# A lower-half split moved between a GpSimd engine's additions, in the third layer of a four-layer conditional network

## The chip, the cores and the metric

The kernel runs on one core of a Trainium2 chip. The metric is device time in microseconds (us) of one execution. Five engines run beside each other and meet at semaphores: TensorE (PE, matmuls; PEld is its weight load), VectorE (DVE), ScalarE (ACT), GpSimd (POOL) and SyncE (SP, which starts the transfers).

## The reference, cut to what matters

Sixty-four sequences of 64 tokens with 256 features go through four residual layers. The change is in the third, in which each sequence picks one of eight experts:

```
def _L2_cond_ref(x, opcode_onehot, W_up, b_up, W_gate, b_gate, W_down, b_down):
    expert = jnp.argmax(opcode_onehot, axis=-1)
    ...
    up   = jnp.einsum('bsd,bhd->bsh', x, wu) + bu[:, None, :]      # h = 512
    gate = jnp.einsum('bsd,bhd->bsh', x, wg) + bg[:, None, :]
    hidden = jax.nn.silu(up) * gate
    return jnp.einsum('bsh,bdh->bsd', hidden, wd) + bd[:, None, :]

x = x + _L0_cond_ref(x, cond_8, ...)      # base matrix and low-rank experts
x = x + _L1_cond_ref(x, cond_8, ...)      # shared and top-2 experts, gelu
x = x + _L2_cond_ref(x, cond_8, ...)      # top-1 expert, silu
x = x + _L3_cond_ref(x, cond_8, ...)      # masked mixed matrix
```

All is float32. The kernel gets this precision from three matmuls for each product: both operands are split into a high part (a rounded copy) and a low part (what the copy left out), and low x high, high x low and high x high are summed.

## The kernel before, in words

Everything stays transposed in on-chip memory: `acc` holds the running x, features on the partitions, one slice for each sequence. The third layer is `mlp(..., layer=2)`. Sequences are sorted by expert into **blocks** of four (`BLK = 4`), padded to 22 blocks (`N_TOP1`). A loop iteration `it` does two blocks, `u = 0` and `u = 1`, so block b = 2*it + u, and each block has two steps `s` of 256 hidden features (`spb = 2`). No scheduler is at work: each engine's list of instructions is written out by hand, and the waits on semaphores are in the code. For a block b the engines do this:

- **POOL, `fetch(b)`** copies the block's four sequences out of `acc` into a buffer `xa`, four instructions on line 1437 (the sequence numbers come from a table, so each copy has a register load ahead of it). `xa` is one buffer: fetch(b) first waits for x_lo(b-1) (`s_xg`), and for all additions of block b-3 (`s_add`).
- **ACT, `x_hi(b)`** (line 1597) rounds `xa` into the upper half of `xg`. ACT does it in block b-1, right behind the activations (line 1625) of that block's first step, and ahead of the splits of weights (`split_gu`, line 1584, and `split_dn`, line 1591) and of the rounding of the step's hidden values (line 1638).
- **POOL, `x_lo(b)`** (line 1445) subtracts the rounded copy from `xa` and writes the lower half of `xg`. `xg` has two buffers, by u.
- **PE, `project`** (matmuls `bank<-xg,whl`) waits for x_lo(b) at the block's first step, and then does 24 matmuls a step; `down` (matmuls `bank<-ahl,whl`) does 12. The order on PE is project(b,0), down(b-1,1), project(b,1), down(b,0), project(b+1,0): 72 matmuls a block.
- **DVE** makes in a step the product of the two projections (line 1715), the low part of the gate and up weights (line 1656), of the hidden values (line 1724, for which `down` waits) and of the down weights (line 1662). In the first step of block b it then makes `output(b-1)` (line 1680), which weighs the finished block b-1 into the one buffer `y_b`, once all four additions of block b-2 have read the values before (`s_add`).
- **POOL, `add(b)`** adds `y_b` to `acc`, four instructions on line 1470, once output(b) is done (`s_y`).

`routed2` strings POOL's parts of one block together. In the code before, a pass for block b is x_lo(b), fetch(b+1), add(b-2). The first pass (blocks 2 and 3) and the last (20 and 21) are written out, those between stand in a loop.

The weights of each step come in by a transfer from SP into four buffers; the wait for x_lo is here:

```
if s % spb == 0:
    pe.wait_ge(s_xg, per_xg * (it * 2 + u + 1))
pe.wait_ge(s_wlo, t + 1)
```

Of the kernel before, what the change touches and what calls it, by code (L numbers as in the profile page):

```python
# [22 lines left out]
BLK = 4  # L23
# [77 lines left out]
def wait(eng, sem, value):  # L101

    if not isinstance(value, int) or value > 0:
        eng.wait_ge(sem, value)
# [1206 lines left out]
def mlp(nc, sem, mem, banks, d, layer, s_raws, ahead, parts_of, before):  # L1311
# [69 lines left out]
    def by_batch(ap):  # L1381
        return ap.rearrange("p k (b t) -> p b k t", b=BLK)
# [46 lines left out]
    def gpsimd(pool):  # L1429
        def fetch(b, added):  # L1430


            wait(pool, s_xg, b)
            wait(pool, s_add, BLK * added)
            for j in range(BLK):
                batch = pool.value_load(bslot[0:1, ds(b * BLK + j, 1)], min_val=0, max_val=NB - 1)
                pool.tensor_copy(mem["xa"][:, j * KD * TOK:(j + 1) * KD * TOK],
                                 acc[:, ds(batch, 1), :, :].rearrange("p b k t -> p (b k t)"))\
                    .then_inc(s_xa, 1)

        def x_lo(b, u):

            pool.wait_ge(s_xahi, b + 1)
            pool.wait_ge(s_xa, BLK * (b + 1))
            pool.tensor_tensor(by_batch(xg[:, u, KD:, :]), xa, by_batch(xg[:, u, 0:KD, :].bitcast(F32)),  # L1445
                               ALU.subtract).then_inc(s_xg, 1)

        def gather(it, u):

            b = it * 2 + u  # L1450
            if not (isinstance(it, int) and it == 0):
                wait(pool, s_up, spb * (b - 1))
            for j in range(BLK):
                batch = pool.value_load(bslot[0:1, ds(b * BLK + j, 1)],
                                        min_val=0, max_val=NB - 1)
                pool.tensor_copy(xg[:, u, :, j * TOK:(j + 1) * TOK],
                                 xhl[:, ds(batch, 1), :, :].rearrange("p b k t -> p (b k) t"))\
                    .then_inc(s_xg, 1)

        def add(it, u):  # L1460

            b = it * 2 + u
            slot0 = b * BLK
            pool.wait_ge(s_y, b + 1)
            for j in range(BLK):
                batch = pool.value_load(bslot[0:1, ds(slot0 + j, 1)], min_val=0, max_val=NB - 1)
                a = acc[:, ds(batch, 1), :, :].rearrange("p b k t -> p (b k t)")

                wait(pool, s_add, slot0 + j)
                pool.tensor_tensor(a, a, y[:, j * KD * TOK:(j + 1) * KD * TOK], ALU.add).then_inc(s_add, 1)  # L1470

        def routed(i):
            for u in range(2):
                gather(i, u)
                add(i - 1, u)

        def routed2(i, last):
            for u in range(2):
                b = 2 * i + u
                x_lo(b, u)  # L1480
                if not (last and u == 1):
                    fetch(b + 1, b - 2)
                add(i - 1, u)

        if layer == 1:
            with pool.Fori(1, n_it) as i:
                routed(i)
        else:
            fetch(0, 0)
            x_lo(0, 0)  # L1490
            fetch(1, 0)
            x_lo(1, 1)
            fetch(2, 0)
            routed2(1, False)
            with pool.Fori(2, n_it - 1) as i:
                routed2(i, False)
            routed2(n_it - 1, True)
        for u in range(2):
            add(n_it - 1, u)
# [152 lines left out]
    def vector(dve):  # L1652
# [90 lines left out]
        if layer == 1:  # L1743
            next_lo(*next_split[1], 1)
            next_lo(*next_split[2], 2)

    return Stage(sync, gpsimd, tensor, scalar, vector)


# [233 lines left out]
```

## Time and profile before

| | |
|---|---|
| median of 3 runs | 1231.69 us (1230.74 to 1233.67) |
| the profiled execution | 1233.43 us, of which the span of the profile is 1231.7 us |
| busy share: PE, DVE, ACT, POOL | 97%, 72%, 58%, 37% |
| POOL, busy tenths in slices 31 to 40 of 40 | 3 5 6 6 7 6 7 2 2 2 |
| granted TensorE clock, whole span | 0.992 of full speed |
| third layer, from its first `x_lo` to its last | 942.4 to 1131.5 us |

The span is the time from the first instruction to the last; the execution's own time lies 1.7 us above it. A matmul's end is modelled, so PE looks busy nearly always, and what it loses is read from the start times of matmuls that follow each other. A slice is 30.8 us.

### The profile page before, as it was taken

Reading aid. Unit: us, or ns where it says so; the run is one execution under the profiler, and the core shown is the slowest. Engines: PE = TensorE matmul, PEld = TensorE weight load, DVE = VectorE, ACT = ScalarE, POOL = GpSimd, SP = SyncE. Lnnn points to the kernel's source line nnn. Section 1 sums busy time; section 2 is a strip of 40 time slices with the busy share of each in tenths; the row PEclk is TensorE's granted clock in tenths of the full one; section 3 lists DMA queues with packets and bytes.
Section 4 is the critical chain, followed back from the end, with each engine's and each line's share of the span. In section 5 each row is a group of like instructions: output and inputs, shape, how many; then the busy total and the mean of one; then the engine's idle time right before and its main releaser. Section 6 shows DMA issues by size and latency. Waiting matters only on the chain. (4 is left out here: it accounts for less than half of the span.)

```text
span 1231.7 us, 27265 instructions
## 1 busy us (share of the span) xinstructions
PE 1197.1 (97%) x8180; PEld 1054.4 (86%) x8180; DVE 890.6 (72%) x1352; ACT 709.1 (58%) x1185; POOL 451.9 (37%) x716
## 2 busy tenths in 40 slices
PE   7889999999999999999999999999998999999898
PEld 7778888888888888888888888899998999999787
DVE  7956676767777766776677677777776888887575
ACT  4345555555555555555555555666666777766353
POOL 5541132223213233332343333233223566767222
PEclk9899999999999999999999999999998999999999
DMA  5132444444444444444444444566682555453122
GB/s 147 66 129 103 163 169 149 142 156 162 160 163 169 160 141 157 155 158 162 168 168 140 157 149 155 167 215 218 211 241 79 185 189 168 175 179 103 28 54 66
DMA packets 57139, 185.48 MB, mean 151 GB/s; under 512 B 6368, under 2 KB 29152, under 8 KB 57056
## 3 DMA queue, kind: packets, MB, share of 16 engines
q1 hardware_dynamic: 57056, 184.45, 44.7%
q8 instruction: 43, 0.70, 0.2%
q14 instruction: 40, 0.33, 0.1%
HBM read 177.09 MB, written 7.34 MB: 150 GB/s over the span
## 5 line engine op out<-in xcount | busy, mean ns | idle before, releaser
L735 PE MATMUL bank<-xg,whl 128*128 128x256 f32 (+1 forms) x736 | 222.6, 303 | 3.8 <-POOL xg L1445 3.6
L737 PE MATMUL bank<-xg,whl 128*128 128x256 f32 (+1 forms) x736 | 221.1, 300 | 0.0
L736 PE MATMUL bank<-xg,whl 128*128 128x256 f32 (+1 forms) x736 | 221.0, 300 | 0.0
L735 PE MATMUL bank<-ahl,whl 128*128 128x256 f32 (+1 forms) x608 | 207.8, 342 | 8.5 <-DVE ahl L518 5.7
L957 POOL TENSOR_TENSOR acc<-acc,y 128x128 f32 x168 | 105.3, 627 | 274.6 <-DVE y L1265 201.8
L737 PE MATMUL bank<-ahl,whl 128*128 128x256 f32 (+1 forms) x608 | 202.4, 333 | 0.0
L736 PE MATMUL bank<-ahl,whl 128*128 128x256 f32 (+1 forms) x608 | 201.9, 332 | 0.0
L1137 ACT ACTIVATE ahl<-bank 128x512 fp32r<-128x512 f32 x136 | 81.6, 600 | 156.7 <-DVE bank L1218 156.7
L1218 DVE TENSOR_TENSOR bank<-bank,gel 128x512 f32<-128x512 f32 x136 | 94.9, 698 | 77.2 <-ACT gel L1131 38.8
L735 PEld LDWEIGHTS bank<-xg,whl 128*128 128x128 f32 x736 | 138.6, 188 | 12.2 <-issue 5.9
L736 PEld LDWEIGHTS bank<-xg,whl 128*128 128x128 f32 x736 | 138.7, 189 | 5.9
L737 PEld LDWEIGHTS bank<-xg,whl 128*128 128x128 f32 x736 | 138.7, 188 | 5.7
L735 PE MATMUL bank<-xhl,whl 128*128 (+2 forms) x352 | 131.2, 373 | 5.6 <-DVE xhl L483 3.0
L736 PE MATMUL bank<-xhl,whl 128*128 (+2 forms) x352 | 130.5, 371 | 0.0
L737 PE MATMUL bank<-xhl,whl 128*128 (+2 forms) x352 | 130.4, 371 | 0.0
L735 PEld LDWEIGHTS bank<-ahl,whl 128*128 128x128 f32 x608 | 115.0, 189 | 16.7 <-DVE ahl L518 6.6
L1223 DVE TENSOR_TENSOR ahl<-bank,ahl 128x512 fp32r<-128x512 f32 x136 | 93.5, 687 | 45.3 <-ACT ahl L1137 45.3
L737 PEld LDWEIGHTS bank<-ahl,whl 128*128 128x128 f32 x608 | 114.9, 189 | 11.4
L1470 POOL TENSOR_TENSOR acc<-acc,y_b 128x128 f32 x120 | 86.4, 720 | 95.5 <-DVE y_b L1678 55.8
L736 PEld LDWEIGHTS bank<-ahl,whl 128*128 128x128 f32 x608 | 115.1, 189 | 6.4
L1131 ACT ACTIVATE gel<-bank 128x512 f32<-128x512 f32 x136 | 81.6, 600 | 58.8 <-PE bank L737 55.1
L1656 DVE TENSOR_TENSOR whl<-raw,whl 128x1024 fp32r<-128x1024 f32 x73 | 91.5, 1253 | 18.8 <-ACT whl L1584 18.5
(192 smaller groups left out, 2782.6 us busy)
## 6 DMA issues: line engine op xcount, KB each, us to landing
raw<-in_w SPq DMA_DIRECT2D x208, 768.0 KB, 4.4
acc<-in_x SPq DMA_DIRECT2D x8, 512.0 KB, 3.7
parts<-w_parts SPq DMA_DIRECT2D x16, 256.0 KB, 5.5
out<-gel SPq DMA_DIRECT2D x24, 128.0 KB, 2.4
stage<-in_weight SPq DMA_DIRECT2D x16, 128.0 KB, 3.8
stage<-in_mask SPq DMA_DIRECT2D x16, 128.0 KB, 4.0
w_parts<-stage SPq DMA_DIRECT2D x32, 64.0 KB, 3.6
w_parts<-last SPq DMA_DIRECT2D x16, 64.0 KB, 3.9
```

The costliest lines, as they stand in the source:

```text
L735: mm(out, w_lo, x_hi, start=start, stop=False, **kw)
L736: mm(out, w_hi, x_lo, start=False, stop=False, **kw)
L737: return mm(out, w_hi, x_hi, start=False, stop=stop, **kw)
L957: pool.tensor_tensor(a, a, src[:, j * KD * TOK:(j + 1) * KD * TOK], ALU.add).then_inc(s_add, 1)
L1131: se.activation(gel[:, 0, :], ps_gate[:, :], ACT.Gelu_apprx_tanh).then_inc(s_gel, 1)
L1137: se.activation(ahl[:, c, 0, :], act1[:, :], ACT.Copy).then_inc(s_ahi, 1)
L1218: nc.vector.tensor_tensor(act1[:, :], ps_up[:, :], gel[:, 0, :], ALU.mult).then_inc(s_act, 1)
L1223: nc.vector.tensor_tensor(ahl[:, c, 1, :], act1[:, :], ahl[:, c, 0, :].bitcast(F32), ALU.subtract).then_inc(s_alo, 1)
L1470: pool.tensor_tensor(a, a, y[:, j * KD * TOK:(j + 1) * KD * TOK], ALU.add).then_inc(s_add, 1)
L1656: nc.vector.tensor_tensor(whl[:, p, 1, 0:GU], raw[:, s % RAWS, 0:GU], whl[:, p, 0, 0:GU].bitcast(F32), ALU.subtract).then_inc(s_wlo, 1)
```

## The change

`add` takes a list of sequence numbers `js`, so that it can be done in two halves. `routed2` no longer begins with x_lo(b): a pass for block b is now fetch(b+1), the first two additions of block b-2, x_lo(b+1), the last two additions of block b-2. x_lo(2) is done ahead of the first pass.

```
-        def add(it, u):
+        def add(it, u, js=range(BLK)):
 
             b = it * 2 + u
             slot0 = b * BLK
             pool.wait_ge(s_y, b + 1)
-            for j in range(BLK):
+            for j in js:
...
         def routed2(i, last):
             for u in range(2):
                 b = 2 * i + u
-                x_lo(b, u)
                 if not (last and u == 1):
                     fetch(b + 1, b - 2)
-                add(i - 1, u)
+                add(i - 1, u, range(0, BLK // 2))
+                if not (last and u == 1):
+                    x_lo(b + 1, 1 - u)
+                add(i - 1, u, range(BLK // 2, BLK))
...
             fetch(2, 0)
+            x_lo(2, 0)
             routed2(1, False)
```

Only POOL's list changes. At the start of the written-out first pass, before the change, this stands on POOL (a TENSOR_LOAD reads a sequence's number; the words in brackets are the semaphores waited for; line 1470 is an addition of block 0, line 1445 is x_lo(3), line 1437 a copy of fetch(4)):

```order
L1466 TENSOR_LOAD bslot
L1466 ISA x2
L1470 ISA [waits s_add_2]
L1470 TENSOR_TENSOR acc<-acc,y_b 128x128
L1445 TENSOR_TENSOR xg<-xa,xg 128x4x2x64 [waits s_xa_2,s_xahi_2]
L1436 TENSOR_LOAD bslot [waits s_add_2,s_xg_2]
L1436 ISA x2
L1437 ISA
L1437 COPY xa<-acc 128x128
```

The same place after the change, from the second addition of block 0 on:

```order
L1470 TENSOR_TENSOR acc<-acc,y_b 128x128
L1445 TENSOR_TENSOR xg<-xa,xg 128x4x2x64 [waits s_xa_2,s_xahi_2]
L1466 TENSOR_LOAD bslot [waits s_y_2]
L1466 ISA x2
L1470 ISA [waits s_add_2]
L1470 TENSOR_TENSOR acc<-acc,y_b 128x128
```

x_lo(3) has moved ahead of two additions; the same wait for ACT's `x_hi` (`s_xahi_2`) now holds these two back too, and fetch(4) stands behind them.

In the loop, before the change, x_lo of a block stands behind the last addition, and the fetch right behind it, with its wait for that x_lo ahead of the register load (lines 1443 and 1444 are the register work of x_lo's waits):

```order
L1443 REGISTER_ALU
L1444 REGISTER_ALU [waits s_xahi_2]
L1445 TENSOR_TENSOR xg<-xa,xg 128x4x2x64 [waits s_xa_2]
L104 ISA [waits s_xg_2]
L1436 ISA [waits s_add_2]
L1436 TENSOR_LOAD bslot
L1436 ISA x2
L1437 ISA
L1437 COPY xa<-acc 128x128
```

In the loop after the change, this stands between x_lo's subtraction and the end of the third addition:

```order
L1445 TENSOR_TENSOR xg<-xa,xg 128x4x2x64 [waits s_xa_2]
L1466 ISA [waits s_y_2]
L1466 TENSOR_LOAD bslot
L1466 ISA x2
L1470 ISA [waits s_add_2]
L1470 TENSOR_TENSOR acc<-acc,y_b 128x128
```

Two additions, with their register loads, have come between x_lo and the fetch; the fetch's waits now stand behind an addition and no longer behind x_lo. The counts are the same: for each block one x_lo, four copies and four additions.

## Rows read from the trace of the kernel before

**Rows 1.** The page: busy time, share of the span and instructions of each engine.
```profile
PE 1197.1 (97%) x8180; PEld 1054.4 (86%) x8180; DVE 890.6 (72%) x1352; ACT 709.1 (58%) x1185; POOL 451.9 (37%) x716
```

**Rows 2.** Stages: us, busy us (instructions) by engine, clock, DMA share, GB/s.
```profile
978.00:996.00 18.00, 18.00 (x154) 18.00 (x154) 17.06 (x27) 13.94 (x24) 12.14 (x18) 1.00 0.52 177
1068.00:1086.00 18.00, 17.28 (x144) 16.90 (x144) 14.61 (x24) 12.79 (x22) 12.91 (x19) 1.00 0.52 175
```

**Rows 3.** Waits of PE and of POOL, 1013 to 1131 us: total us, times, longest.
```profile
PE bank L735 <- POOL xg L1445: 3.6, 12, 0.4
POOL xa L1437 <- POOL xg L1445: 11.9, 13, 1.0
POOL acc L1470 <- POOL acc L1470: 10.3, 40, 0.5
POOL acc L1470 <- issue: 7.2, 13, 0.6
```

**Rows 4.** POOL in order of time: start us, duration us, [idle before, releaser].
```profile
1013.63 1.30 POOL L1445 TENSOR_TENSOR xg<-xa,xg 128x512 fp32r<-128x512 f32 x1
...
1049.91 1.30 POOL L1445 TENSOR_TENSOR xg<-xa,xg 128x512 fp32r<-128x512 f32 x1
1052.17 1.21 POOL L1437 COPY xa<-acc 128x128 f32 x2 [0.96 <-POOL xg L1445]
1053.66 1.04 POOL L1437 COPY xa<-acc 128x128 f32 x2 [0.28 <-issue]
1055.29 0.47 POOL L1470 TENSOR_TENSOR acc<-acc,y_b 128x128 f32 x1 [0.58 <-issue]
1056.05 0.47 POOL L1470 TENSOR_TENSOR acc<-acc,y_b 128x128 f32 x1 [0.28 <-POOL acc L1470]
1056.81 1.11 POOL L1470 TENSOR_TENSOR acc<-acc,y_b 128x128 f32 x1 [0.29 <-POOL acc L1470]
1058.10 0.46 POOL L1470 TENSOR_TENSOR acc<-acc,y_b 128x128 f32 x1 [0.18 <-POOL acc L1470]
1058.51 1.76 POOL L1445 TENSOR_TENSOR xg<-xa,xg 128x512 fp32r<-128x512 f32 x1
...
1131.54 1.30 POOL L1445 TENSOR_TENSOR xg<-xa,xg 128x512 fp32r<-128x512 f32 x1
```

**Rows 5.** ACT in order of time, the same block.
```profile
1054.74 0.64 ACT L1597 ACTIVATE xg<-xa 128x512 fp32r<-128x512 f32 x1 [0.63 <-POOL xa L1437]
1055.28 1.04 ACT L1584 ACTIVATE whl<-raw 128x1024 fp32r<-128x1024 f32 x1
```

**Rows 6.** DVE in order of time, the same block.
```profile
1050.20 0.88 DVE L1680 SCALAR_TENSOR_TENSOR y_b<-bank,btab,wslot 128x256 f32<-128x256 f32 x2 [0.58 <-POOL acc L1470]
...
1056.35 1.25 DVE L1656 TENSOR_TENSOR whl<-raw,whl 128x1024 fp32r<-128x1024 f32 x1 [0.68 <-ACT whl L1584]
1057.52 0.68 DVE L1724 TENSOR_TENSOR ahl<-bank,ahl 128x512 fp32r<-128x512 f32 x1
1058.12 0.98 DVE L1662 TENSOR_TENSOR whl<-raw,whl 128x512 fp32r<-128x512 f32 x1
```

**Rows 7.** PE in order of time: first matmul of `down`, first of the next block.
```profile
1058.64 0.28 PE L735 MATMUL bank<-ahl,whl 128*128 128x256 f32 x1
...
1060.51 0.36 PE L735 MATMUL bank<-xg,whl 128*128 128x256 f32 x1 [0.27 <-POOL xg L1445]
```

**Rows 8.** POOL in order of time, the first pass.
```profile
963.92 1.17 POOL L1470 TENSOR_TENSOR acc<-acc,y_b 128x128 f32 x1 [0.23 <-POOL acc L1470]
...
966.89 1.32 POOL L1445 TENSOR_TENSOR xg<-xa,xg 128x512 fp32r<-128x512 f32 x1
...
970.93 0.29 POOL L1437 COPY xa<-acc 128x128 f32 x1 [0.29 <-issue]
972.02 1.49 POOL L1470 TENSOR_TENSOR acc<-acc,y_b 128x128 f32 x1 [0.80 <-DVE y_b L1680]
```

**Rows 9.** ACT in order of time, `x_hi(3)`.
```profile
965.94 0.63 ACT L1597 ACTIVATE xg<-xa 128x512 fp32r<-128x512 f32 x1
```

More of the change, by code:

```diff
@@ L1458, in gather, with add @@
                     .then_inc(s_xg, 1)
-        def add(it, u):
+        def add(it, u, js=range(BLK)):
             b = it * 2 + u
@@ L1464, in add @@
             pool.wait_ge(s_y, b + 1)
-            for j in range(BLK):
+            for j in js:
                 batch = pool.value_load(bslot[0:1, ds(slot0 + j, 1)], min_val=0, max_val=NB - 1)
@@ L1479, in routed2 @@
                 b = 2 * i + u
-                x_lo(b, u)
                 if not (last and u == 1):
                     fetch(b + 1, b - 2)
-                add(i - 1, u)
+                add(i - 1, u, range(0, BLK // 2))
+                if not (last and u == 1):
+                    x_lo(b + 1, 1 - u)
+                add(i - 1, u, range(BLK // 2, BLK))
         if layer == 1:
@@ L1493, in gpsimd @@
             fetch(2, 0)
+            x_lo(2, 0)
             routed2(1, False)
```

## The prediction, made before the changed kernel was run

> **What bounds the kernel now.** I read the page's first table, then the third layer in stages, then who waited there for whom, then one block of it in order of time. The page shows PE busy 97% of the span and POOL 37% [rows 1]; by that alone nothing on POOL would matter. The stages show otherwise. Early in the layer 18 us hold 154 matmuls, 0.117 us each, so that a block of 72 needs 72 x 0.117 = 8.42 us; later the same stretch holds 144, at the same full clock [rows 2]. PE's only wait there is for x_lo, 12 times [rows 3]. Its size is better read from starts: `down` starts at 1058.64 and the next block at 1060.51, 1.87 us for 12 matmuls that need 12 x 0.117 = 1.40 [rows 7]. So 0.47 us a block is lost, 12 times: 5.6 us in all. That is everything which x_lo's lateness can be said to cost.
>
> Why is x_lo late? From 1013.63 to 1131.54 there are 13 blocks, so POOL's own period is 117.91 / 13 = 9.07 us [rows 4]. POOL waits in this stretch for no other engine: its list of waits holds only its own previous instruction, and issue, the longest of them in [rows 3]. So POOL, busy on paper for 12.9 of 18 us [rows 2], is full: the rest is gaps between short instructions (0.28 to 0.96 us) and time that is counted as busy and isn't: one addition takes 0.47 us and the next 1.11, one x_lo 1.30 and the next 1.76 [rows 4]. Each long one overlaps a subtraction on DVE with both inputs in SBUF: the 1.11 us addition at 1056.81 meets line 1656 (1056.35 to 1057.60) and ends 0.32 us behind it; x_lo at 1058.51 meets line 1662, which itself took 0.98 us, having started beside an addition [rows 4, 6]. They go one after the other.
>
> The Trainium skill has the same as a rule (SBUF — State Buffer, "Who interferes with whom"): a VectorE instruction with two SBUF inputs contends with a GpSimd instruction that reads SBUF, and the order of issue decides who is blocked. The trace agrees, 1.11 against 0.47 us. By that rule moving x_lo is not free even if POOL's work stays equal, as it changes who is first.
>
> **The start of a block has a second bound, close behind x_lo.** Call F the end of a fetch; here F = 1053.66 + 1.04 = 1054.70 [rows 4]. ACT is already waiting: x_hi starts at 1054.74 after 0.63 us idle, then comes line 1584, to 1056.32 [rows 5]. DVE's line 1656 starts at 1056.35, line 1724 ends at 1058.20 [rows 6], and `down`, which needs it, starts at 1058.64, 0.44 us later [rows 7]. Twelve matmuls on, at 1060.04, the next block could start; x_lo ends at 58.51 + 1.76 = 1060.27, and the block starts at 1060.51. So PE starts at F + 5.81, and with x_lo for nothing it starts at F + 5.34. Both bounds hang on the fetch, and the fetch isn't earlier in the new order: ahead of fetch(b+1) stand, as before, x_lo(b) and all additions of block b-3. x_lo only moves from behind the fetch's four additions to behind two of them. The gain that x_lo's place alone can bring is thus 0.47 us once, not 0.47 us a block. A gain for each block needs a shorter period on POOL.
>
> **Term 1, the first pass: +2.0 us.** Before, x_lo(3) starts at 966.89, right behind the fourth addition of block 0, whose second had ended at 963.92 + 1.17 = 965.1. x_hi(3) ends at 965.94 + 0.63 = 966.57 [rows 8, 9], and it depends on PE and ACT, which are no faster at this place. After, POOL has done its two additions by 965.1, stands idle for 1.5 to 1.8 us, and starts x_lo(3) at about 966.8, as before. The two additions that used to fill this time now follow, and fetch(4) follows them. Their price is 2 x 0.47 + 0.28 = 1.2 us bare, and 2.3 us where one meets line 1656 and the fetch's gap grows. Fetch(4) ended at 971.22 before; its end moves to about 973.5. Of this, the next addition gives back 0.2 (its 0.80 us wait for DVE's `output` against the usual 0.58) [rows 4, 8]. Once POOL is full, such a delay is never made good; if POOL becomes faster than PE, it is. Bounds: 0 and +2.3; I take +2.0, as POOL is full soon after.
>
> **Term 2, POOL's period: +1.4 us.** Instructions and their number are equal; gaps and collisions change.
> - Gaps. Out go x_lo to copy, 0.96, and one addition to addition, 0.28. In come addition to copy and x_lo to addition, which the trace doesn't show in this place. The first has its waits ahead of the register load just as x_lo to copy has, so 0.96. The second lies between nothing (copies that had been held up follow without a gap, two in 1.21 us) and 0.28 [rows 4]. Sum: -0.28 to 0; I take -0.25, since x_lo is long and its successor's load can pass under it.
> - Collisions. x_lo starts at F + 0.58 + 0.47 + 0.28 + 0.47, less 0.05 of overlap, = F + 1.75. Line 1656 is ready at F + 1.65 [rows 6], while the second addition still runs. They meet in every block, where x_lo met line 1662 before. With x_lo first, the block on POOL is: x_lo 1.30; line 1656 1.25; the third addition's 0.32 behind it; 0.18 and the fourth, 0.46, or 0.64 more (1.11 - 0.47) if line 1662 gets ahead of it; gap 0.96; the four copies as they stand now, 1052.17 to 1054.70, 2.53; gap 0.58; two additions to the next x_lo, 0.47 + 0.28 + 0.47 - 0.05 = 1.17 [rows 4, 6]. Sum 8.75, or 9.39: -0.32 to +0.32 against 9.07. DVE's second line 1656 of a block moves too (below) and can hold up copies that are free now; the pair that met it takes 1.21 us, and bare it would be 2 x 0.29 and a gap [rows 4, 8], so this is 0.2 to 0.3 more at the most.
>
> From -0.32 to +0.55 a block I take +0.1: the middle of the two sums, and part of the last. It counts for 14 blocks, 8 to 21: +1.4 us, bounds -4.5 and +7.7.
>
> **Term 3, from F to PE: +0.5 us, once.** If x_lo goes first, line 1656 waits for its end at F + 3.05, 1.4 us later than now. Of that `down` has 0.44 us to spare, so it and the next block are 0.96 us late: F + 5.34 + 0.96 = F + 6.3, against F + 5.81 now. If line 1656 goes first, it is F + 5.34: -0.5. I take +0.5. PE would then show waits for line 1724 in place of those for x_lo.
>
> DVE's `output` is queued ahead of the next product (line 1715) and the next line 1656. It now starts once line 1662 ends, at F + 4.4, or waits 0.58 us for the fourth addition, which ends at F + 3.86 [rows 4, 6]. After, that addition ends at F + 3.05 + 1.25 + 0.32 + 0.18 + 0.46 = F + 5.3 (5.9 if it is held up), so `output` starts 1.1 us later or more. PE is itself 0.96 us late then, so the second half of the block sees only some tenths, for which I put nothing into the sum; it is part of the upper bound. The end of the layer is left as it is: POOL has only 6 additions behind x_lo(21) instead of 4, while PE works on the last block for 8.42 us. No transfer moves.
>
> **Sum.** +2.0 + 1.4 + 0.5 = +3.9 us on the profiled execution's 1233.43 (span 1231.7 and 1.7 around it), 1237.3. That execution lies 1.7 us above the median of the runs, so for the median 1231.69 + 3.9 = 1235.6. A change within 0.2%, 2.5 us, is about what can't be told from none.
>
> **The rivals.**
> - *Faster: POOL's period falls below PE's need.* The gaps save 0.25 us a block, and x_lo and line 1656 fall so that their waits hide other gaps. For it: the lower of the two sums is 8.75, and more than 1 us of the block shown is collisions (0.64 + 0.46 on two instructions alone). Against it: the order puts x_lo on line 1656. It decides once the period is below about 8.7; then PE nears 8.42, gets back 12 x 0.47 = 5.6 us, and term 1 is absorbed: 1226. With half of it, 1229. Chance 0.17.
> - *No change.* Period 9.07 or a little less, term 1 partly given back: 0 to +2.4, 1232.5. For it: equal work on a full engine. Chance 0.28.
> - *The forecast*, +2.5 to +6: chance 0.42.
> - *Much slower: DVE and POOL drive each other.* The fourth addition is behind line 1662 each time, `output` is late, and with it the second line 1656, on which copies then wait: a block of 9.6 us. 2.0 + 7.7 + 0.5 = +10, 1242; with two thirds of it 1239. Chance 0.13.
>
> **The numbers.** Faster is the first rival, 0.17; same is 0.28; slower is 0.42 + 0.13 = 0.55. The range goes from the half-gain, 1229, to 1240.5, which leaves out the full gain and the worst of the last case.
>
> **What would show it.** POOL's line 1445 for block 3 at about 966.8 with an idle of 1.5 us or more before it, for ACT: term 1; without it the term is wrong. The mean distance of the last 13 x_lo: 9.1 to 9.3 by the forecast, under 8.7 by the first rival. PE's waits: for line 1724 in place of line 1445; ACT still idle ahead of x_hi, for the copies. If PE has no wait left and ACT doesn't wait for copies, the reading that the fetch sets the pace is wrong.

## The result and the profile after

The changed kernel takes 1229.49 us (median of 11 runs, 1227.41 to 1233.12) against 1231.95 for the kernel before (11 runs, 1230.64 to 1233.67): a ratio of 0.9978, interval 0.9968 to 0.9987. It is 2.5 us faster, where 3.9 us slower was forecast. The profiled execution took 1227.7 us, its span 1226.0; it lies near the lower end of its kernel's runs, and the profiled execution of before near the upper end of its own, so the two profiles lie further apart than the medians. The time lies inside the forecast range only because the range also took in the half-gain of a rival; that is luck, as the sign is wrong.

The page's first table shows next to nothing of the change, as before [rows 1]:

```profile
PE 1194.2 (97%) x8180; PEld 1052.4 (86%) x8180; DVE 906.3 (74%) x1352; ACT 706.9 (58%) x1185; POOL 451.1 (37%) x716
```

The stages do. This is the view of [rows 2], for the kernel after:

```profile
978.00:996.00 18.00, 18.00 (x154) 18.00 (x154) 16.79 (x26) 14.06 (x23) 12.44 (x19) 1.00 0.53 175
...
1068.00:1086.00 18.00, 17.86 (x148) 17.41 (x147) 17.54 (x26) 13.26 (x24) 12.98 (x19) 1.00 0.52 174
```

PE does 148 matmuls in the later stretch instead of 144, and DVE is busy for 17.5 us of 18 instead of 14.6. The waits answer to [rows 3], here from 978 to 1125 us. No matmul of PE has one left, for x_lo or anything else; POOL still waits for nobody but itself:

```profile
POOL xa L1437 <- issue: 16.4, 35, 1.1
POOL xa L1437 <- POOL acc L1470: 13.3, 16, 0.9
POOL acc L1470 <- POOL acc L1470: 6.2, 33, 0.5
POOL acc L1470 <- issue: 5.6, 16, 0.6
```

One block of POOL, in order of time, to be laid beside [rows 4]:

```profile
1052.82 1.30 POOL L1445 TENSOR_TENSOR xg<-xa,xg 128x512 fp32r<-128x512 f32 x1
1054.08 1.45 POOL L1470 TENSOR_TENSOR acc<-acc,y_b 128x128 f32 x1
1055.71 0.46 POOL L1470 TENSOR_TENSOR acc<-acc,y_b 128x128 f32 x1 [0.18 <-POOL acc L1470]
1056.97 0.29 POOL L1437 COPY xa<-acc 128x128 f32 x1 [0.80 <-POOL acc L1470]
1057.71 0.29 POOL L1437 COPY xa<-acc 128x128 f32 x1 [0.46 <-issue]
1058.46 1.34 POOL L1437 COPY xa<-acc 128x128 f32 x2 [0.45 <-issue]
1060.08 0.86 POOL L1470 TENSOR_TENSOR acc<-acc,y_b 128x128 f32 x1 [0.27 <-issue]
1061.11 0.46 POOL L1470 TENSOR_TENSOR acc<-acc,y_b 128x128 f32 x1 [0.18 <-POOL acc L1470]
1061.54 1.30 POOL L1445 TENSOR_TENSOR xg<-xa,xg 128x512 fp32r<-128x512 f32 x1
```

And DVE in the same block, beside [rows 6] (lines have moved by 3: 1659 is the old 1656, 1665 the old 1662, 1683 the old 1680):

```profile
1053.00 2.21 DVE L1659 TENSOR_TENSOR whl<-raw,whl 128x1024 fp32r<-128x1024 f32 x1
1055.13 0.68 DVE L1727 TENSOR_TENSOR ahl<-bank,ahl 128x512 fp32r<-128x512 f32 x1
1055.73 0.98 DVE L1665 TENSOR_TENSOR whl<-raw,whl 128x512 fp32r<-128x512 f32 x1
```

The block lasts 61.54 - 52.82 = 8.72 us, against a mean of 9.07. By **the port** I mean here what lets only one go on of a subtraction on DVE with two SBUF inputs and an instruction on POOL. Line 1659 meets x_lo, stands 1 us until x_lo has ended (it takes 2.21 us, and 1.21 where it meets nothing), and then has the port for 1.2; the third addition, which follows x_lo without any gap, stands behind it for that time. All of this was forecast as the lower of two sums, 8.75. On PE, beside [rows 7]: `down` starts 0.27 us behind the matmul before it, in place of 0.12, and the next block follows it at once.

```profile
1055.94 0.38 PE L735 MATMUL bank<-ahl,whl 128*128 128x256 f32 x1
```

Fetch(13) ended at F = 1049.81 + 1.28 = 1051.09 (its last two copies, in the block before), `down` starts at F + 4.85 and block 13 at 1057.46, F + 6.37. F + 6.3 was forecast.

Not every block lasts 8.72 us. Of the last 13, two last 9.07 and 9.09. In those the fourth addition takes 1.0 us and not 0.46; first POOL, then DVE, in one of them:

```profile
1036.30 1.45 POOL L1470 TENSOR_TENSOR acc<-acc,y_b 128x128 f32 x1
1037.93 1.01 POOL L1470 TENSOR_TENSOR acc<-acc,y_b 128x128 f32 x1 [0.18 <-POOL acc L1470]
```

```profile
1037.94 0.68 DVE L1665 TENSOR_TENSOR whl<-raw,whl 128x512 fp32r<-128x512 f32 x1
1039.20 0.88 DVE L1683 SCALAR_TENSOR_TENSOR y_b<-bank,btab,wslot 128x256 f32<-128x256 f32 x2 [0.57 <-POOL acc L1470]
```

The two starts lie 0.01 us apart (in the block shown before, 0.02). Where the addition has the port, it takes 0.46 and line 1665 0.98; where line 1665 has it, 0.68 and 1.01, and `output` waits 0.57 us more for the addition. Call these **short** and **long** blocks. The recorded starts don't tell which it will be: in all 18 blocks from x_lo(3) on, the addition is on record first, by 0.01 to 0.03 us, and in three of them it still loses.

The first pass, beside [rows 8]:

```profile
962.50 1.18 POOL L1470 TENSOR_TENSOR acc<-acc,y_b 128x128 f32 x1 [0.23 <-POOL acc L1470]
965.23 1.31 POOL L1445 TENSOR_TENSOR xg<-xa,xg 128x512 fp32r<-128x512 f32 x1 [1.55 <-ACT xg L1600]
```

POOL stands idle for 1.55 us for ACT's x_hi(3), as forecast.

**Where the time went.** Both layers counted from the start of x_lo(2) (958.12 and 956.71), to the start of the last addition (1148.31 and 1142.58): 190.19 us before, 185.87 after, 4.3 less in this pair of profiles. It is made up of: the end of fetch(4), 13.10 to 15.89, +2.8; fetch(4) to fetch(21), 17 blocks, 155.9 to 148.6, -7.3; fetch(21) to PE's start of block 21, 5.77 to 6.12, +0.35; the rest, -0.1. The median gain is 2.5 us; how many blocks of the other executions are long isn't on record.

PE shows why the 2.8 us at fetch(4) cost nothing. Here are its first matmuls of blocks 4 and 7, before the change and then after it:

```profile
980.57 0.28 PE L735 MATMUL bank<-xg,whl 128*128 128x256 f32 x1
...
1006.15 0.30 PE L735 MATMUL bank<-xg,whl 128*128 128x256 f32 x1
```

```profile
979.14 0.28 PE L735 MATMUL bank<-xg,whl 128*128 128x256 f32 x1
...
1004.80 0.28 PE L735 MATMUL bank<-xg,whl 128*128 128x256 f32 x1
```

Counted from x_lo(2), block 4 starts at 22.45 and 22.43 us and block 7 at 48.03 and 48.09: the same in both kernels. Fetch(4) ended 9.35 us ahead of block 4 before and 6.54 after, and about 6 is what the start of a block needs. PE sets the pace up to here, and the delay used up a lead. Only from block 8 on do the two part: 57.04 and 56.74 us, and 174.77 and 170.58 at block 21.

### The profile page after: what moved, and what is told of

It reads as the page before. It is cut to its first block and busy times, and to the rows that moved or that the text cites. A ratio compares the mean times of both kernels' runs of the same rounds, so it can differ in the third digit from the quotient of the medians.

```text
span 1226.0 us, 27273 instructions
## 1 busy us (share of the span) xinstructions
PE 1194.2 (97%) x8180; PEld 1052.4 (86%) x8180; DVE 906.3 (74%) x1352; ACT 706.9 (58%) x1185; POOL 451.1 (37%) x716
## 5 line engine op out<-in xcount | busy, mean ns | idle before, releaser
L1470 POOL TENSOR_TENSOR acc<-acc,y_b 128x128 f32 x120 | 91.0, 758 | 85.6 <-DVE y_b L1681 55.9
L1659 DVE TENSOR_TENSOR whl<-raw,whl 128x1024 fp32r<-128x1024 f32 x73 | 105.9, 1451 | 10.6 <-ACT whl L1587 10.2
```

What stands on the lines that cost most here:

```text
L1659: nc.vector.tensor_tensor(whl[:, p, 1, 0:GU], raw[:, s % RAWS, 0:GU], whl[:, p, 0, 0:GU].bitcast(F32), ALU.subtract).then_inc(s_wlo, 1)
```

## The experiments

The **period** is the mean distance of the last 13 x_lo; **long** is how many of these 13 distances lie at 9.05 to 9.12 us, where the kernel has the two levels; **layer** is x_lo(2) to the last addition, as above. All three are of one profiled execution; the ratios are of the timed runs, against the kernel before.

| kernel | median us | ratio [interval] | period | long | layer |
|---|---|---|---|---|---|
| before | 1231.95 | 1 | 9.07 | | 190.2 |
| changed | 1229.49 | 0.9978 [0.9968, 0.9987] | 8.74 | 2 | 185.9 |
| e1_first_old | 1231.75 | 0.9998 [0.9988, 1.0008] | 8.94 | 8 | 189.3 |
| e2_hoist_before | 1226.10 | 0.9946 [0.9931, 0.9961] | 8.50 | | 183.0 |
| e3_hoist_after | 1226.12 | 0.9947 [0.9932, 0.9963] | 8.49 | | 182.9 |
| e4_extra_after | 1231.67 | 0.9986 [0.9975, 0.9998] | 8.77 | 2 | 186.8 |
| e5_drain_after | 1231.42 | 0.9999 [0.9989, 1.0009] | 8.89 | 6 | 188.9 |
| e6_extra_before | 1236.37 | 1.0043 [1.0029, 1.0056] | 9.23 | | 193.5 |
| e7_extra_mid_after | 1237.12 | 1.0045 [1.0033, 1.0057] | 9.22 | | 194.0 |
| e8_cut3 | 1226.27 | 0.9960 [0.9947, 0.9973] | 8.58 | 0 | 183.7 |
| e9_nudge_after | 1233.64 | 1.0014 [1.0005, 1.0023] | 8.97 | 9 | 190.6 |
| e10_half_third | 1225.31 | 0.9951 [0.9938, 0.9965] | 8.55 | 0 | 182.9 |
| e11_cut1 | 1228.30 | 0.9972 [0.9960, 0.9984] | 8.79 | 2 | 188.0 |
| e12_hoist_cut3 | 1224.49 | 0.9941 [0.9927, 0.9954] | 8.52 | 0 | 182.7 |

**e1_first_old: the idle of the first pass taken out.**

```
-            routed2(1, False)
+            routed2(1, False, (BLK, 2))   # block 2: x_lo(3) behind all four additions
```

> The changed kernel, with the old order for one block alone: in the first pass x_lo(3) stands behind all four additions of block 0. Theory A (POOL's period sets the pace and a delay of the fetch is never made good): the idle of 1.55 us ahead of x_lo(3) goes, fetch(4) ends about 2.5 us sooner after x_lo(2), and since POOL stays full the layer ends 2 to 2.5 us sooner: 0.9980 to 0.9982 of the changed kernel, about 0.996 of the kernel before. Theory B (the new order gains because PE no longer waits for x_lo): nothing is gained over the changed kernel, 0.998 of the kernel before, as x_lo(3) has 3 us to spare at this place in both.

Nothing is gained, so the forecast's theory fails here. Fetch(4) does end 3.05 us sooner (12.84 us behind x_lo(2), not 15.89), but the idle has only moved one block on. POOL, at x_lo(4):

```profile
970.02 1.18 POOL L1470 TENSOR_TENSOR acc<-acc,y_b 128x128 f32 x1 [0.22 <-POOL acc L1470]
972.74 1.30 POOL L1445 TENSOR_TENSOR xg<-xa,xg 128x512 fp32r<-128x512 f32 x1 [1.54 <-ACT xg L1601]
```

As soon as x_lo stands early, POOL can't run further ahead than ACT lets it, and PE, at its full pace here, sets when ACT gets there. Fetch(5) ends at 24.7 in it, at 24.2 in the changed kernel and at 22.9 before; fetch(6) at 33.4, 33.0 and 33.0. That the median is even above the changed kernel's goes with the long blocks, 8 of 13.

**e2_hoist_before and e3_hoist_after: one register load ahead of the fetch's waits.**

```
+            early = number(0)          # the first sequence's number
             wait(pool, s_xg, b)
             wait(pool, s_add, BLK * added)
```

> The kernel before, with one register load of fetch moved ahead of the fetch's two waits; x_lo stays behind all four additions. Theory A (the gain is the shorter sum of gaps on POOL): the gap from x_lo to the first copy falls from 0.9 to 0.2-0.4 us, the period from 9.07 to about 8.6, and the kernel is 4 to 7 us faster (0.994 to 0.997). Theory B (the gain is x_lo's place): no change within 0.2%, or at most what follows from the few tenths by which everything shifts. Theory C (collisions with DVE on the port swallow any gap that is saved): period stays 9.0 to 9.1, 0.999 to 1.001.

> The changed kernel with the same early register load; the gap it shortens is that from the last addition to the first copy, 0.80 to 0.87 us. Theory A: POOL's period would fall to 8.2 by its own sum, so DVE (97% busy in that stretch) or PE (8.5 us a block) becomes the bound: period 8.53 to 8.6, and 2 to 3 us less than the changed kernel, 0.9955 to 0.9965 of the kernel before. Theory D (in the changed kernel DVE is the bound already, as its line 1659 is held up for 1 us in every block): the period stays 8.7 and POOL shows idle time released by another engine; 0.998 of the kernel before.

The load reads the first sequence's number, which depends on neither wait (the second, in fetch(b), is for the additions of block b-4, not b-3). With x_lo left in its old place, behind four additions, the gap behind it falls from 0.96 to 0.26 us (in every other block from 0.89 to 0.34) and the period from 9.07 to 8.50. That is 5.9 us, more than twice what the change brings. x_lo's place (theory B) is thus not needed for a gain, and gaps are not swallowed (C). POOL in e2, x_lo meeting line 1658 (the old 1656) and now held up for 1 us, and PE's stage:

```profile
1055.05 2.39 POOL L1447 TENSOR_TENSOR xg<-xa,xg 128x512 fp32r<-128x512 f32 x1
1057.69 0.44 POOL L1439 COPY xa<-acc 128x128 f32 x1 [0.26 <-POOL xg L1447]
```

```profile
1068.00:1086.00 18.00, 18.00 (x154) 18.00 (x153) 16.40 (x26) 13.94 (x24) 12.86 (x20) 1.00 0.58 192
```

PE is back at its full 154 matmuls. The same load moved in the changed kernel ends at the same 8.49 (e3), a little below what was expected. PE is the bound there: from block 8 to block 21 it starts a block every 8.53 us. DVE did not hold the period at 8.7, so theory D is out; its 17.5 busy us of 18 held 1 us a block of standing for the port.

**e4_extra_after and e6_extra_before: a copy of 0.26 us more in each block.**

```
                 add(i - 1, u, range(BLK // 2, BLK))   # e6: add(i - 1, u)
+                pool.tensor_copy(mem["idle"][:, 0:SLOTS2], wslot[:, 0:SLOTS2])
```

> The changed kernel with one more short copy on POOL in each block behind the last addition, between buffers nobody else uses (about 0.25 us and up to 0.2 of gap). Theory A (POOL sets the pace): the period grows by 0.3 to 0.5 us, 5 to 8 us in all over the changed kernel (1.002 to 1.005 of the kernel before). Theory B (x_lo's place alone counts): x_lo(b) ends 3.5 us ahead of PE's need in the changed kernel, so the extra copy costs under 1 us: 0.998. Theory D (DVE sets the pace): under 1 us as well.

> The kernel before, with one more short copy on POOL in each block, between the last addition and x_lo. If POOL sets the pace in the kernel before (theories A and A'): x_lo comes 0.26 to 0.5 us later in each block and the period is 9.3 to 9.5, 3 to 7 us slower, 1.003 to 1.006. If DVE or PE did: no change, 0.999 to 1.001.

e6 comes out as it must if POOL sets the pace in the kernel before, 4.4 us slower, with 0.16 us more a block in the last 13 (less than the 0.23 at least that was expected) and 1.2 us more in one early block, from x_lo(4) to x_lo(5). In e4 the levels stay 8.71 and 9.08, and the reason is in POOL's rows:

```profile
1051.65 0.46 POOL L1470 TENSOR_TENSOR acc<-acc,y_b 128x128 f32 x1 [0.18 <-POOL acc L1470]
1052.05 0.72 POOL L1486 COPY idle<-wslot 128x88 f32<-128x88 f32 x1
1053.00 0.30 POOL L1437 COPY xa<-acc 128x128 f32 x1 [0.23 <-issue]
```

The copy passes inside the gap of 0.80 us that the fetch's register load leaves behind the last addition. The median is 2.2 us above the changed kernel's all the same, between what the theories expected, and why isn't settled; e4 alone says nothing of who sets the pace, and e7 asks again.

**e5_drain_after: the gap behind x_lo put back.**

```
                     x_lo(b + 1, 1 - u)
+                    pool.wait_ge(s_xg, b + 2)
                 add(i - 1, u, range(BLK // 2, BLK))
```

> The changed kernel, with a wait for x_lo's own end ahead of the third addition's register load; in the changed kernel that addition follows x_lo without a gap, and then stands held up for 1 us, until DVE's long subtraction (line 1659) ends. Theory A (the gain is the plain sum of gaps on POOL): a gap of 0.7 to 0.9 us comes back in each block, the period rises to 9.3 or more, 6 to 9 us slower than the changed kernel: 1.003 to 1.006 of the kernel before. Theory A' (the gain is that gaps and held-up time on POOL now lie over each other): the gap passes while DVE has the port for 1.2 us, so the addition ends when it did before; period 8.7 to 8.8, 0.998 to 0.999.

```profile
1056.73 1.30 POOL L1445 TENSOR_TENSOR xg<-xa,xg 128x512 fp32r<-128x512 f32 x1
1058.86 0.58 POOL L1470 TENSOR_TENSOR acc<-acc,y_b 128x128 f32 x1 [0.82 <-POOL xg L1445]
```

A gap of 0.82 us is back, and the addition ends 2.71 us behind x_lo's start, to the hundredth as in the changed kernel (54.08 + 1.45 - 52.82). The levels are the same two. So the plain sum of gaps (A) isn't it: a gap is free where DVE has the port anyway (A'). But the period, 8.89, and the ratio, 0.9999, lie above the range of A' as well: the median is 1.9 us above the changed kernel's, with 6 long blocks for 2, and why more of them lose here isn't settled.

**e7_extra_mid_after: the same copy, where POOL has no gap.**

```
+                pool.tensor_copy(mem["idle"][:, 0:SLOTS2], wslot[:, 0:SLOTS2])
                 if not (last and u == 1):
                     x_lo(b + 1, 1 - u)
```

> The changed kernel, with the short copy between the second addition and x_lo, where POOL has no gap; behind the last addition it passed inside a gap and left the period at 8.71. Theory A' (POOL and DVE together make the cycle, by way of x_lo, line 1659, the two last additions, the fetch): the copy is on the cycle, the period goes from 8.72 to 8.9-9.1, 3 to 6 us slower than the changed kernel, 1.000 to 1.003 of the kernel before. Theory B (x_lo's earliness is the gain): x_lo still ends 3 us ahead of PE's need, so nothing changes, 0.998. A second way in which it could come out at 0.998 or below: the shift lets line 1659 start ahead of x_lo instead of behind it, and that order is as fast.

The 0.26 us copy costs 0.48 a block and 7.6 us in all over the changed kernel, although x_lo ended 3.3 us ahead of PE's need there. Theory B is out for good. It also costs more than A' had expected (8.9 to 9.1). The rows show what is new: line 1660 is on the port first (here by 0.03 us, and so in each of the last 13 blocks), and x_lo stands behind it; that this order is as fast, the expectation's last guess, is wrong. POOL, then DVE:

```profile
1057.61 2.36 POOL L1445 TENSOR_TENSOR xg<-xa,xg 128x512 fp32r<-128x512 f32 x1
```

```profile
1057.58 1.22 DVE L1660 TENSOR_TENSOR whl<-raw,whl 128x1024 fp32r<-128x1024 f32 x1
...
1061.74 0.88 DVE L1684 SCALAR_TENSOR_TENSOR y_b<-bank,btab,wslot 128x256 f32<-128x256 f32 x2 [1.22 <-POOL acc L1470]
```

**e8_cut3 and e11_cut1: x_lo behind three additions, or one** (`range(0, 3)` and `range(0, 1)` for `BLK // 2`).

> x_lo behind three of the four additions instead of two. Theory A (gaps alone): the gaps are the same kinds as in the changed kernel, so the same period, 8.7, and 0.998. Theory A': only one addition can lie behind x_lo where line 1659 has the port; x_lo comes 0.7 us later after the fetch, so line 1659 goes first and x_lo waits for it, 1 us or more; then the period can be anything from 8.5 to 9.3, and what decides is again whether held-up time lies over a gap. Theory B (earliness): a gain between none and the changed kernel's.

> x_lo behind one of the four additions. Behind two the period is 8.72 or 9.08, behind three 8.58, behind four 9.07. By theory A' the place matters only for what meets on the port: behind one, x_lo starts at about F + 1.0 and, for ACT's x_hi, never before F + 0.7; line 1659 is ready at F + 1.65 and finds x_lo on the port until F + 2.3, then goes ahead of the second addition; three additions are left behind x_lo, and output waits for the last of them, 0.7 us later than in the changed kernel. Expected: 8.9 to 9.4 a block, 1.000 to 1.004 of the kernel before. If earliness were the gain (theory B), it would be the best of all, below 0.998.

Behind three the period is shortest, 8.58, and behind one it is 8.79. Earlier is thus not better. In e8 x_lo still goes ahead of line 1660 and takes 1.30 us, against the expectation by A'. Behind three, only one addition is left behind x_lo; it is held up with line 1660 as in the changed kernel, and no fourth one follows that could lose the port to line 1666. e11 came out below its range, under the 0.998 of theory B but not the best, as that theory had it: it has the two levels too, at 8.75 and 9.08.

**e9_nudge_after and e10_half_third: two tries to shift the race.** In e9 the short copy stands ahead of the fourth addition; in e10 the third addition does half its columns, and half of its result is left out.

```
+                if layer == 2 and j == BLK - 1:                                    # e9
+                    pool.tensor_copy(mem["idle"][:, 0:SLOTS2], wslot[:, 0:SLOTS2])
...
+                half = KD * TOK // 2 if layer == 2 and j == 2 else KD * TOK        # e10
+                pool.tensor_tensor(a[:, 0:half], a[:, 0:half], y[:, j * KD * TOK:j * KD * TOK + half], ALU.add)
```

> The changed kernel with a short copy (0.26 us) between the third and the fourth addition. So far blocks of the new order last either 8.72 us or 9.08, and the long ones are those in which DVE's line 1662 gets the port ahead of the fourth addition (1.02 us instead of 0.46). Theory R (a race of two starts that lie 0.02 us apart decides each block's level): with the fourth addition 0.1 to 0.2 us later it loses each time, nearly all blocks last 9.08 to 9.3, and the time is 3 to 6 us above the changed kernel's: 1.000 to 1.003 of the kernel before, with runs closer together. If the level has another cause: a mix of 8.72 and 9.08 as before, each 0 to 0.2 longer, 0.998 to 1.000.

> The changed kernel with the third addition of each block done on half of its columns (the other half is left out of the output), so that the fourth starts about 0.1 us sooner. Theory R: the fourth wins every time, no block of 9.08 is left, all last 8.5 to 8.65, and the time is 3 to 5 us below the changed kernel's: 0.9945 to 0.996 of the kernel before, and its runs lie closer together than the changed kernel's 5.7 us. If the level has another cause, blocks of about 9.0 remain and the median falls by about 1.5 us, what 0.1 us a block is worth.

e9 has 9 long blocks of 13 and is 4.2 us above the changed kernel; nearly all had been expected. The copy fits into the gap of 0.18 us but for its end, at 1059.14, and so does not delay the fourth addition on record: it starts 1.63 us behind the third, as without the copy, 0.03 us ahead of line 1667, and loses nevertheless. As e1 has 8 long blocks without any copy, the count of 9 shows little; the median over 11 runs does. POOL, then DVE:

```profile
1058.89 0.25 POOL L1470 COPY idle<-wslot 128x88 f32<-128x88 f32 x1
1059.12 1.02 POOL L1472 TENSOR_TENSOR acc<-acc,y_b 128x128 f32 x1
```

```profile
1059.15 0.67 DVE L1667 TENSOR_TENSOR whl<-raw,whl 128x512 fp32r<-128x512 f32 x1
```

e10 has no long block: all distances from x_lo(5) to x_lo(20) are 8.57 to 8.59. It is 4.2 us below the changed kernel, with 2.9 us between the ends of its 5 runs, where the 11 of the changed kernel have 5.7. Some 2 us of the 4.2 are the shorter block itself (8.58 for 8.72, 15 times); the rest is about what the missing long blocks are worth. The addition starts 0.17 us ahead of line 1667; POOL, then DVE:

```profile
1055.91 0.46 POOL L1471 TENSOR_TENSOR acc<-acc,y_b 128x128 f32 x1 [0.18 <-POOL acc L1471]
```

```profile
1056.08 0.85 DVE L1667 TENSOR_TENSOR whl<-raw,whl 128x512 fp32r<-128x512 f32 x1
```

**e12_hoist_cut3: the best version found.** Three additions ahead of x_lo, and the early register load.

> x_lo behind three additions and the fetch's first register load ahead of its waits. Each alone brought PE close to its own need (8.58 and 8.50 us a block; 72 matmuls at 0.118 us are 8.5). Together they can't go below 8.43 to 8.5: 0.9945 to 0.9955 of the kernel before, no better than the early load alone by more than 1 us. If PE was not the bound there, the period falls on, to 8.3 or less, and the time to 0.993.

1224.49 us, 7.5 below the kernel before and a little under its range; its interval overlaps those of e2 and e3. The period, 8.52, is PE's own need: from block 4 to block 21 PE starts a block every 8.53 us, so the layer has nothing more to give on POOL.

## Why the prediction was wrong

- *What bounds the layer: right.* POOL's period sets the pace, in the kernel before (e2, e6) and, together with DVE, in the changed one (e3, e7). PE's waits for x_lo are where it shows, not what it is; x_lo's earliness is worth nothing by itself (e2, e7, e11). Its size was too small: with PE's need at 8.53 us and not 8.42, a block of 9.07 loses 0.54, 14 times, close to the 7.5 us that e12 gains; I had 0.47, 12 times.
- *The sign that should have refuted it came.* I had written that the reading of the fetch as what sets the pace is wrong if PE has no wait left and ACT doesn't wait for copies. Both are so: PE's matmuls show no wait, and x_hi starts behind ACT's own work, at 1051.38 in the block shown, 0.29 us behind F. The sign was badly chosen. The fetch still holds PE, but on POOL and DVE: two additions, x_lo at F + 1.73, line 1659, line 1727, and `down` at F + 4.85.
- *Term 1, +2.0 us: wrong.* The idle was there, 1.55 us, and fetch(4) was 2.8 us later. But "I take +2.0, as POOL is full soon after" failed: fetch(4) was 3 us earlier than PE needed it, and PE starts block 7 at the same time in both kernels. The old order lost its lead by itself: from fetch(4) to fetch(6) it took 9.83 and 10.04 us a block, the new one 8.34 and 8.76, and at fetch(6) both stood at 33.0 us. e1, which takes the idle away there, gained nothing. The term is about 0.
- *Term 2, +1.4 us: the step that failed most.* Of the bracket of -0.32 to +0.55 us a block I took +0.1; measured is 8.74 - 9.07 = -0.33, for 14 blocks -4.6 us. The sign of the gaps was read well (-0.25). What failed was to add collisions on top. In the last 13 blocks POOL's x_lo took 1.44 us, its four additions 2.89 and its four copies 2.12, and they take 1.30, 3.22 and 1.96: 6.45 us busy a block before and 6.48 after. So the collisions kept their price, while the rest of the block fell from 2.62 to 2.26. x_lo's new collision is paid by DVE, which had idle time, and the addition behind it is held up where its own gap would have been (e5). The lower sum, 8.75, is a short block to 0.03 us, in part by luck: from the first copy on, the copies and the two additions were held up for 0.59 us more than it had (2.83 and 1.46 us for 2.53 and 1.17), and its gaps of 0.96 and 0.58 us were 0.80 and 0.28; the rest, 0.16, came off at the third addition. The upper sum, 9.39, is the long block, which costs 9.08: of the 0.56 us that the fourth addition loses, 0.2 comes back at the next copies, which line 1659 then holds up less (1.13 for a pair in place of 1.34 us).
- *Term 3, +0.5 us: right.* In the full stretch PE starts at F + 6.31 to 6.40 in place of 5.79 to 5.89. The waits named for it, for line 1724, are a few tenths on the weight loads only.
- *The sum.* With the measured terms: 0 - 4.6 + 0.5 = -4.1, near the -4.3 of this pair of profiles; the median of all runs says -2.5. The difference, 1.8 us, is of the size of five blocks going from short to long at 0.36 us. That this is what tells the other executions apart is likely from e9 and e10, and not shown, as they have no profile.
- *The rivals.* The one that held is "faster", at 0.17, though only half of it: the period stopped at 8.7, where I had it begin to decide. "Much slower" had the fourth addition behind line 1662 each time, and a block of 9.6: in e1 it is so eight times running, and the block stays at 9.08. The slowest order tried, e7 with 1237 us, has x_lo behind the long subtraction instead.

## What to carry to other kernels

Where two engines share a port and both are nearly full, don't just add what is held up to what is a gap: the two may lie over each other, and such a pair costs once. Before an instruction is moved to be earlier, look for register loads that stand behind a wait without need: moving one of them brought 5.9 us for one line, where the new order brought 2.5. A delay counts only where its engine has no lead: look first who sets the pace at that place. And a period that hangs on two starts 0.02 us apart has two values; shift one of them by a tenth of a microsecond or more before judging an order by its median.

## What the runs showed of the hardware that was not expected

- Where a POOL addition and a DVE subtraction started 0.00 to 0.03 us apart on record, either could get the port, differently from block to block in one execution, though the addition was never on record second (changed kernel, e1, e5, e9). In e10, with 0.17 us between them, the addition got it each time. It is worth about 0.36 us a block.
- On GpSimd a register load behind the wait for the instruction just ahead showed as a gap of 0.72 to 0.98 us; with the load ahead of the wait, 0.26 to 0.34 were left in the full stretch (e2). An independent copy of 0.26 us passes inside the longer gap (e4).
- The Trainium skill (SBUF — State Buffer, "Who interferes with whom") says that the order of issue decides who blocks. The runs agree: the same pair, x_lo and the long subtraction, is 1.30 and 2.21 us in the changed kernel and 2.36 and 1.22 us in e7.
